# A total order of some 2,000 steps, laid out anew

**Profile.** One profiled execution on the slowest core, in us unless ns is written; L12 is line 12 of the kernel. 1 busy time (PEld: TensorE's weight loads), 2 busy tenths in 40 slices (PEclk: granted clock), 3 DMA queues, 4 the chain that ended last, 5 costly groups with the idle time before them and its releaser, 6 DMA issues.

```text
span 381.0 us, 9284 instructions; the slowest of 8 cores (375.2 to 381.0 us)
## 1 busy us (share of the span) xinstructions
PE 331.9 (87%) x3193; PEld 263.1 (69%) x3193; DVE 322.1 (85%) x833; ACT 284.1 (75%) x786; POOL 218.0 (57%) x313
## 2 busy tenths in 40 slices
...
## 3 DMA queue, kind: packets, MB, share of 16 engines
...
## 4 chain that ended last, share of the span: by engine, by line
DVE 43%; PE 23%; POOL 16%; issue 7%; DMA 6%; ACT 3%; SPq 2%; DVEq 0%; ACTq 0%; POOLq 0%
DVE KQ L955 9%; DVE vc L955 8%; POOL laneA L659 7%; POOL laneX L656 7%; DVE UP L1058 6%; DVE VQ L1138 3%; PE ring L1512 3%; DVE ssr L1035 3%; DMA ckq<-in_L_attn_conv_q_dram 2%; PE ring L1186 2%; PE ring L1494 2%; PE ring L1333 2%; DVE VQ L1106 1%; PE ring L1463 1%; DVE laneA L1153 1%
## 5 line engine op out<-in xcount | busy, mean ns | idle before, releaser
L629 POOL TENSOR_TENSOR gm<-gparts,mle 128x512 fp32r<-128x512 f32 x48 | 49.2, 1046 | 23.1 <-PE ring L1242 18.0
L659 POOL TENSOR_TENSOR laneA<-laneA,laneX 96x30 f32<-96x30 f32 (+14 forms) x105 | 57.4, 546 | 8.2
L656 POOL TENSOR_TENSOR laneX<-laneA 96x30 f32<-96x30 f32 (+14 forms) x105 | 55.4, 528 | 7.7
L955 DVE SCALAR_TENSOR_TENSOR vc<-ring,cvv,vc 128x255 f32<-128x255 f32 (+1 forms) x144 | 58.0, 471 | 1.6 <-ACT vc L786 1.4
L668 POOL TENSOR_TENSOR rO<-ov,mhalf 128x8 f32<-128x8 f32 x12 | 19.8, 1653 | 60.1 <-DVE ov L1121 59.8
L955 DVE SCALAR_TENSOR_TENSOR KQ<-ring,ckq,KQ 128x255 f32<-128x255 f32 (+2 forms) x126 | 50.7, 470 | 3.0 <-ACT KQ L754 2.6
L1058 DVE SCALAR_TENSOR_TENSOR UP<-ring,cj,decays 128x256 f32<-128x256 f32 x96 | 39.6, 476 | 5.9 <-PE ring L1298 4.5
L696 ACT ACTIVATE junk<-VQ 128x128 f32<-128x128 f32 x96 | 29.0, 307 | 5.5 <-issue 3.3
L1106 DVE SCALAR_TENSOR_TENSOR VQ<-ring,eG,VQ 128x256 f32<-128x256 f32 x48 | 20.4, 475 | 12.0 <-PE ring L1463 11.2
L810 ACT ACTIVATE VQ<-ring,sqk 128x128 f32<-128x128 f32 x96 | 27.3, 381 | 4.4 <-PE ring L1326 4.4
L1317 PE MATMUL ring<-xnT,wv 128*128 128x256 f32 x96 | 27.4, 417 | 2.2 <-ACT sq L775 1.1
...
## 6 DMA issues: line engine op xcount, KB each, us to landing
...
```

Source lines behind the costliest of these rows:

```text
L629: ins = nc.gpsimd.tensor_tensor(out=gm[:, n, :, :, :], in0=bc(gparts[:, n, :, 2 * a:2 * a + 2].rearrange("p t h -> p h t"), 3, P), in1=mle ...
L656: link(nc.gpsimd.tensor_tensor(t, A[:, 0:m, j:j + 1].broadcast_to([LANES, m, n]), A[:, j:j + 1, j + 1:BLK].broadcast_to([LANES, m, n]), AL ...
L659: link(nc.gpsimd.tensor_tensor(w, w, t, ALU.add))
L955: ins = nc.vector.scalar_tensor_tensor(acc[:, n, s:T], src[:, n * T:n * T + T - s], wt(n)[:, TAPS - 1 - s:TAPS - s], acc[:, n, s:T], ALU.m ...
```

**Starting point.**

| | before |
|---|---|
| time, median of 2 runs | 383.91 us (382.03 to 385.78) |
| profiled execution, time | 382.68 us |
| its span, slowest core | 381.0 us (cores: 375.2 to 381.0) |
| PE (TensorE) busy | 331.9 us, 87% |
| DVE (VectorE) busy | 322.1 us, 85% |
| ACT (ScalarE) busy | 284.1 us, 75% |
| POOL (GpSimd) busy | 218.0 us, 57% |
| chain that ended last, by engine | DVE 43%, PE 23%, POOL 16%, issue 7%, DMA 6% |

**Computes.**

```python
xn = _layernorm(x)
q = silu(conv(xn @ Wq)); k = silu(conv(xn @ Wk)); v = silu(conv(xn @ Wv))   # 4 taps
gk = -exp(A_log) * softplus(xn @ Wgk + dt_bias); beta = sigmoid(xn @ Wb + b_b)
def step(S, inp):                      # 256 tokens of a sequence
    S = S * exp(gt)
    delta = (vt - einsum(kt, S)) * bt
    S = S + einsum(kt, delta)
    return S, einsum(qt, S)
o = rmsnorm(o) * g_norm_weight * g * sigmoid(g)
x = x + o @ Wo + fp4_linear(silu(fp4_linear(xn, w_gate)) * fp4_linear(xn, w_up), w_down)
```

**Patch.** Only the string ORDER is another. It has the same steps; the functions that walk through it are the same. The steps that the prediction names, in the old and the new list ("..." for lines between):

```diff
 ORDER = """
...
-    VT.3.0 QN.2.1 QTr.3.1 VP.2.1 QKs.5.1 GR.0.1 QN.3.1 VTr.5.0 DDg.3.1 SSr.0.1 STORE.0.0 QTr.4.1 VTr.3.0 FW.2.0 QT.5.1
-    VP.4.1 XQ.0.0 QTr.5.1 CJ.0.1 GRr.1.1 GRr.0.1 VPr.2.1 QN.4.1 VPs.1.1 GR.1.1 GRr.2.1 QN.5.1 DD.3.1 TSTORE.0.0 KTr.0.0
-    XQr.0.0 GRr.3.1 DDg.4.1 VP.5.1 DDr.3.1 WT.0.0 DD.4.1 SSr.1.1 WTr.0.0 TFETCH.0.0 DDg.5.1 GR.3.1 DDr.4.1 CJ.1.1 MY.0.0
...
-    GRr.6.3 TFETCH.0.2 GR.5.3 QN.5.3 DDg.5.3 GRr.7.3 SSr.2.3 CJ.2.3 GRr.9.3 VP.1.3 VPr.1.3 DD.5.3 VP.2.3 DDr.5.3 GRr.8.3
-    MY.0.2 MYr.0.2 GRr.10.3 GRr.11.3 VPr.2.3 MY.1.2 MZ.0.2 LOUT.0.3 MY.2.2 MYr.1.2 VPt.1.3 MZ.1.2 MZr.0.2 MYr.2.2
-    MY2.0.2 MZ.2.2 MZr.1.2 HQ.0.2 MY2r.0.2 VPt.2.3 MX.1.2 OT.3.1 HQ.1.2 LLOAD.0.3 VPs.0.3 VP.4.3 MZ2r.0.2 OT.2.1 MZr.2.2
-    MY2r.1.2 E0.0.2 HQ.2.2 OTr.2.1 VPs.1.3 VPr.3.3 MX.2.2 VT.0.3 E0r.0.2 LANEP.0.3 HQ.3.2 WO.2.1 E0.1.2 VPs.2.3 MY2r.2.2
-    E0r.1.2 ES.0.2 VPt.3.3 OTr.3.1 ES.1.2 ESr.0.2 XQ0.0.3 VP.5.3 VTr.0.3 MZ2.2.2 VPs.3.3 KS.0.2 MZ2r.1.2 ESr.1.2 KS.1.2
...
-    AOr.0.2 VPt.5.3 KS.3.2 KTr.0.3 OT.5.1 AOr.1.2 LANEP.3.3 KSr.2.2 SQ.0.2 E0.4.2 KSr.3.2 XQ.0.3 OTr.5.1 XQr.0.3 LD.4.3
-    OTr.4.1 E1.2.2 HT.0.2 E0.5.2 LD.5.3 FU.1.3 E1r.2.2 LD.6.3 SQ.1.2 HTr.0.2 E0r.5.2 E1.3.2 E0r.4.2 FU.0.3 E1r.3.2
-    FUr.1.3 GP.1.2 FUr.0.3 ES.4.2 ESr.4.2 VPs.4.3 FUm.0.3 VPs.5.3 ES.5.2 WO.4.1 VT.1.3 AO.2.2 VTr.1.3 FUm.1.3 AOr.2.2
-    AO.3.2 WO.5.1 AOr.3.2 ESr.5.2 KS.4.2 KSr.4.2 SQ.2.2 YOr.0.1 OS.0.2 KS.5.2 GPr.1.2 VT.3.3 VT.2.3 E1.4.2 LD.7.3
...
+    VPs.0.1 GR.0.1 QN.3.1 VTr.3.0 KTr.0.0 LANEP.6.0 QKs.5.1 LANEP.7.0 QT.4.1 SSr.0.1 VP.2.1 VPr.2.1 DDg.3.1 CJ.0.1
+    XQr.0.0 VPs.1.1 GRr.0.1 FW.2.0 QTr.4.1 VP.3.1 GRr.1.1 VPr.3.1 GRr.2.1 VP.5.1 DD.3.1 GRr.3.1 QT.5.1 QTr.5.1 DDr.3.1
+    VP.4.1 DDg.4.1 WT.0.0 VPr.4.1 STORE.0.0 WTr.0.0 QN.4.1 DD.4.1 QN.5.1 TSTORE.0.0 SSr.1.1 VPr.5.1 TFETCH.0.0 CJ.1.1
+    SSr.2.1 GR.3.1 CJ.2.1 DDr.4.1 MY.0.0 MY.1.0 GRr.7.1 GRr.6.1 FETCH.0.0 MYr.0.0 MZ.0.0 DDg.5.1 MYr.1.0 MY.2.0 MZ.1.0
...
+    DDr.5.3 MY.0.2 MYr.0.2 GRr.10.3 MY.1.2 MZ.0.2 GRr.11.3 MYr.1.2 MY.2.2 XR.0.1 MZr.0.2 MZ.1.2 MY2.0.2 VPr.3.3 MYr.2.2
+    MZ.2.2 MZr.1.2 MY2r.0.2 MX.1.2 LOUT.0.3 OT.2.1 VPt.1.3 MZr.2.2 MZ2r.0.2 MY2r.1.2 HQ.0.2 OT.3.1 OTr.2.1 OTr.3.1
+    HQ.1.2 VPt.2.3 LLOAD.0.3 VPs.1.3 VP.4.3 VPr.4.3 WO.2.1 E0.0.2 WO.3.1 E0.1.2 E0r.0.2 MX.2.2 MZ2r.1.2 HQ.2.2 VT.0.3
...
+    KSr.3.2 E0.5.2 LD.4.3 E1.3.2 WO.5.1 SQ.0.2 ES.4.2 VT.1.3 HTr.1.2 E1.2.2 SQ.1.2 E0r.5.2 E1r.3.2 E1r.2.2 FU.1.3
+    ESr.4.2 LD.5.3 AO.2.2 HTr.0.2 FU.0.3 VTr.1.3 AO.3.2 AOr.2.2 ES.5.2 VPs.4.3 YOr.0.1 FUr.0.3 FUr.1.3 VPs.5.3 ESr.5.2
+    AOr.3.2 SQ.2.2 GS.0.3 FUm.0.3 LD.6.3 OS.0.2 KS.5.2 KS.4.2 KSr.4.2 LD.7.3 SQ.3.2 VT.3.3 GSr.0.3 VTr.3.3 GS.2.3
...
 """
```

More of the change, by code:

```diff
@@ L73 @@
-    VP.4.1 XQ.0.0 QTr.5.1 CJ.0.1 GRr.1.1 GRr.0.1 VPr.2.1 QN.4.1 VPs.1.1 GR.1.1 GRr.2.1 QN.5.1 DD.3.1 TSTORE.0.0 KTr.0.0
-    XQr.0.0 GRr.3.1 DDg.4.1 VP.5.1 DDr.3.1 WT.0.0 DD.4.1 SSr.1.1 WTr.0.0 TFETCH.0.0 DDg.5.1 GR.3.1 DDr.4.1 CJ.1.1 MY.0.0
-    MY.1.0 SSr.2.1 VPr.3.1 CJ.2.1 FETCH.0.0 MYr.0.0 GRr.6.1 MZ.0.0 MYr.1.0 MY.2.0 MZr.0.0 MZ.1.0 GRr.7.1 VPt.2.1 MYr.2.0
-    GR.2.1 MZr.1.0 GRr.5.1 VPr.4.1 GRr.4.1 DD.5.1 GR.4.1 GR.5.1 DDr.5.1 GRr.8.1 MY2.0.0 MZ.2.0 GRr.9.1 MY2r.0.0 GRr.10.1
-    GRr.11.1 VPr.5.1 MX.1.0 MZr.2.0 MY2r.1.0 VT.1.1 VPt.3.1 MZ2r.0.0 FU.0.0 FUr.0.0 E0.0.0 LN.0.2 E0r.0.0 MX.2.0
@@ L78 @@
[L78 to L112, removed]
@@ L113 @@
-    DDg.4.3 SSr.1.3 GR.3.3 VTr.4.2 QT.5.3 DDr.3.3 CJ.1.3 GRr.5.3 DD.4.3 QTr.5.3 FETCH.0.2 QN.4.3 GRr.4.3 GR.4.3 DDr.4.3
-    GRr.6.3 TFETCH.0.2 GR.5.3 QN.5.3 DDg.5.3 GRr.7.3 SSr.2.3 CJ.2.3 GRr.9.3 VP.1.3 VPr.1.3 DD.5.3 VP.2.3 DDr.5.3 GRr.8.3
-    MY.0.2 MYr.0.2 GRr.10.3 GRr.11.3 VPr.2.3 MY.1.2 MZ.0.2 LOUT.0.3 MY.2.2 MYr.1.2 VPt.1.3 MZ.1.2 MZr.0.2 MYr.2.2
-    MY2.0.2 MZ.2.2 MZr.1.2 HQ.0.2 MY2r.0.2 VPt.2.3 MX.1.2 OT.3.1 HQ.1.2 LLOAD.0.3 VPs.0.3 VP.4.3 MZ2r.0.2 OT.2.1 MZr.2.2
-    MY2r.1.2 E0.0.2 HQ.2.2 OTr.2.1 VPs.1.3 VPr.3.3 MX.2.2 VT.0.3 E0r.0.2 LANEP.0.3 HQ.3.2 WO.2.1 E0.1.2 VPs.2.3 MY2r.2.2
@@ L118 @@
-    E0r.1.2 ES.0.2 VPt.3.3 OTr.3.1 ES.1.2 ESr.0.2 XQ0.0.3 VP.5.3 VTr.0.3 MZ2.2.2 VPs.3.3 KS.0.2 MZ2r.1.2 ESr.1.2 KS.1.2
-    MZ2r.2.2 XQ0.1.3 VPr.4.3 KSr.0.2 OT.4.1 E0.2.2 E1.0.2 KSr.1.2 VPr.5.3 E0.3.2 E1r.0.2 E1.1.2 E0r.2.2 E0r.3.2 AO.0.2
-    ES.2.2 ES.3.2 XR.0.1 E1r.1.2 VPt.4.3 HT.1.2 LANEP.1.3 ESr.2.2 WO.3.1 ESr.3.2 KT.0.3 HTr.1.2 AO.1.2 KS.2.2 LANEP.2.3
-    AOr.0.2 VPt.5.3 KS.3.2 KTr.0.3 OT.5.1 AOr.1.2 LANEP.3.3 KSr.2.2 SQ.0.2 E0.4.2 KSr.3.2 XQ.0.3 OTr.5.1 XQr.0.3 LD.4.3
-    OTr.4.1 E1.2.2 HT.0.2 E0.5.2 LD.5.3 FU.1.3 E1r.2.2 LD.6.3 SQ.1.2 HTr.0.2 E0r.5.2 E1.3.2 E0r.4.2 FU.0.3 E1r.3.2
@@ L123 @@
-    FUr.1.3 GP.1.2 FUr.0.3 ES.4.2 ESr.4.2 VPs.4.3 FUm.0.3 VPs.5.3 ES.5.2 WO.4.1 VT.1.3 AO.2.2 VTr.1.3 FUm.1.3 AOr.2.2
-    AO.3.2 WO.5.1 AOr.3.2 ESr.5.2 KS.4.2 KSr.4.2 SQ.2.2 YOr.0.1 OS.0.2 KS.5.2 GPr.1.2 VT.3.3 VT.2.3 E1.4.2 LD.7.3
-    VTr.3.3 E1r.4.2 GP.5.2 GS.0.3 GPr.5.2 GS.2.3 KSr.5.2 GP.0.2 E1.5.2 VT.5.3 VTr.2.3 VT.4.3 GSr.0.3 SQ.3.2 GPr.0.2
-    OG.1.2 STORE.0.3 VTr.5.3 YO.0.2 KT.1.3 AO.4.2 TSTORE.0.3 OG.0.2 AOr.4.2 E1r.5.2 GP.3.2 OT.0.2 TFETCH.0.3 GP.4.2
-    GSr.2.3 VTr.4.3 SQ.4.2 KTr.1.3 GPr.3.2 AO.5.2 FETCH.0.3 OTr.0.2 AOr.5.2 OT.1.2 GP.2.2 GPr.4.2 HQ.0.3 WO.0.2 MY.0.3
@@ L128 @@
-    OTr.1.2 SQ.5.2 MYr.0.3 XR.0.2 GPr.2.2 MY.1.3 OS.1.2 MZ.0.3 MY.2.3 MYr.1.3 MZr.0.3 MZ.1.3 MYr.2.3 MY2.0.3 OS.2.2
-    OG.2.2 MZr.1.3 MZ.2.3 MY2r.0.3 MZr.2.3 MX.1.3 GS.1.3 MZ2r.0.3 E0.0.3 GSr.1.3 E0.1.3 E0r.1.3 WO.1.2 OG.3.2 ES.1.3
-    MY2r.1.3 E0r.0.3 OG.4.2 ES.0.3 ESr.0.3 ESr.1.3 MX.2.3 KS.1.3 KS.0.3 HQ.1.3 MY2r.2.3 MZ2r.1.3 MZ2.2.3 OG.5.2 KSr.0.3
-    OT.2.2 MZ2r.2.3 E0.2.3 E0.3.3 E1.0.3 E0r.2.3 KSr.1.3 E1.1.3 E0.4.3 HQ.2.3 ES.2.3 E0r.4.3 E1r.0.3 GS.3.3 E0.5.3
-    E0r.3.3 ESr.2.3 AO.0.3 ES.3.3 E1r.1.3 AO.1.3 OTr.2.2 AOr.0.3 ESr.3.3 KS.2.3 HQ.3.3 KS.3.3 GSr.3.3 HT.0.3 KSr.2.3
```

75 lines of the change are left out of this document (70 added, 5 removed).

**Outcome.** The edit cost 1.6% of the run time.

The changed kernel takes 389.69 us (median of 11 runs, 388.0 to 390.47) against 383.35 us (10 runs, 381.65 to 385.78) for the kernel before on the same chip: ratio 1.0157, 95% interval 1.0132 to 1.0183. It is slower by about 6 us.

What follows compares the result with a forecast made beforehand. It took as bounds VectorE, nearly saturated in the middle, one wait of all engines for batch 0's inverses, and a full TensorE at the end; 2 + 0.5 + 1.5 gave 4 us off 383.91, so 380 us, range 373 to 387.

Steps and rivals of the forecast that it cites:

- The first hole stays, with hardly any new work in it.: While batch 0's inverses travel: the 7.67 us that VectorE idles were to get hardly any new work.
- Nothing is added, so only idle time can change.: Whole kernel: the premise that a new order of the same work can change only the engines' idle time; no size given.
- The copy of the last batch's value products (VPr.3.3) stands ahead of an output transpose (OT.2.1) and gives back 2 us near 287 us.: From 280 to 315 us: ScalarE's earlier copy lets VectorE's taps start sooner; about 2 of 2.49 idle us come back.
- One product less ahead of VectorE's last piece of the inverses, half a us.: Last batch's lane pieces: one product of 0.53 us moves behind the last piece, winning half a us.
- The other moves shave a wait of some tenths each, 1.5 us.: Across four batches: the many remaining moves each shorten a wait by some tenths of a us, estimated at 1.5 us.
- The strongest other side, 389 us: Kernel's end: last inverses wait for output products and a silu, come 5 us later and delay the full TensorE tail; 389 us.

**Why the prediction was wrong.**

The main cause of the measured 6 us: the new order is worse in and just behind the first hole, the stretch up to about 122 us in which batch 0's triangular inverses travel through memory and every engine comes to wait. From batch 0's last decayed key products (UP, L1058) to its last addition to the outputs (L1114) it was 103.5 us before and 108.9 after, sums of the cores' medians: 5.4 us. Two things make it, and each hides part of the other.

One is the order itself. Behind the hole it makes VectorE wait for a silu, a key product and an output product: with the new order only from about 124 to 185 us of the list, at full clock, these three waits were 3.3 us on one core and the stage from batch 1's last UP to batch 0's outputs grew from 34.8 to 38.3 us. The other is TensorE's clock: from 100 to 130 us it was 0.83 to 1.00 on the eight cores before and 0.73 to 0.84 after. With 16 idle products added in the hole, five cores kept the full clock from 111 to 117 us, and the stage that holds the hole, from batch 0's last UP to batch 1's, fell from 72.8 to 69.6 us (68.7 before). But the old order loses to the clock as well. Cores alike in clock took 101.4 us before and 105.9 after (at 1.00, the latter with the idle products), or 104.0 before and 106.3 to 108.1 after (at 0.83 to 0.84). So of the 5.4 us the order is about 2.3 to 4.5 and the clock the rest, an estimate from five cores.

Taking the low clock out of the hole does not bring the time back: with the idle products the next stage grew from 36.1 to 38.6 us, the clock now fell at 123 to 128 us on seven of the eight cores, and the kernel took 392.26 us. Batches 2 and 3 add 1.3 and 2.3 us, of the latter 1.6 by one short VectorE operation that fell beside GpSimd's copy; the start had gained 1.3.

The steps, one by one:

- *The first hole stays, with hardly any new work in it.* It did not stay, it grew. VectorE's idle time and drawn-out operations from 89 to 130 us, and in the same work of the new order, rose from 7.8 to 12.1 us (mean of the cores). VectorE came to the hole ahead of the old order and ran out of work at 99.4 us instead of 103.7 (one core), and the weights it then needed came at 105.4 us as before: the lead was lost. On that core TensorE's own wait ahead of these weights ended 2.5 us earlier, but it then had four transposes more to run first, and its value products took 1.92 us instead of 1.03 at half clock. Later, batch 1's last key products stand behind 16 joins of batch 0 (MY2.0.0, 1.97 us on that core) that the old list has behind them. The prediction asked only what moves into the hole, and not what a lead ahead of it is worth, nor what stands in TensorE's list between its wait and the work that VectorE needs. The transfers of the inverses were issued 2.5 us earlier too, and yet the stage ended later.
- *Nothing is added, so only idle time can change.* Wrong as a premise. With as many instructions VectorE was busy 327.2 us instead of 322.1, TensorE 335.8 instead of 331.9 (slowest cores). Order changes durations: by the clock that TensorE is granted, and by what runs beside an operation. ScalarE even had three table loads fewer (29 instead of 32), and the kernel was slower all the same.
- *The copy of the last batch's value products (VPr.3.3) stands ahead of an output transpose (OT.2.1) and gives back 2 us near 287 us.* The mechanism was right, the size too large: VectorE's wait for it was 1.40 us on one core and 1.02 on the mean, and it is gone. But from the last UP to the end it is 105.0 us before and 105.2 after, so nothing of it reached the end. With the new order from about 275 us on alone, no gain showed either: ratio 1.0033 [1.0003, 1.0063], and that stage was 106.5 us.
- *One product less ahead of VectorE's last piece of the inverses, half a us.* Not seen in that same stage of 105.2 us.
- *The other moves shave a wait of some tenths each, 1.5 us.* This is the term that failed most: together they cost. The new order in the first quarter of the list alone, in the second or in the third gave ratios of 1.0064, 1.0133 and 1.0126. The first does shorten the start by 1.6 us and then loses 4.3.
- *The strongest other side, 389 us: the last batch's inverses, made to wait for output products, come late, and the full end with them.* The time came nearly true by luck, for another reason: the end, where this would show, lost 0.2 us.

The Trainium skill, "TensorE: Matmul & The Clock Gate", section "Part 1: The HAM clock gate", tells of a TensorE clock that a monitor of its activity halves and gives back, and of kernels that swing between the two. This trace agrees as to the two levels (0.50 or 1.00 in windows inside a stretch). On one core the clock from 111 to 121 us was 0.51 behind 9.74 busy us of 20 (from 80 to 100 us) with the new order, and 0.66 behind 14.29 with the old one.

What stays open. Why the fall comes on some cores and not on others is not explained: in the kernel before, cores without it in 111 to 118 us ended at 375 to 377 us, those with it at 377 to 381. In the kernel after, the two cores that end last (0 and 5, 387.9 and 387.8 us) are the two with half clock from 241 to 245 us (0.57 and 0.63), and their stage from batch 2's last UP to batch 3's takes 77.6 to 77.8 us instead of 75.8. With the idle products in the first hole six cores had such a stretch and took 76.6 to 78.0 us there, the two others 75.8 and 75.9; no run set this clock by itself. Nor did any run bring back the loss behind the hole: with the silu moved behind other work, with two operations put into the wait for the key product, and with the idle products, the moved silu and the moved short operation together, the stage from batch 1's last UP to batch 0's outputs was 36.0 to 39.2 us, with the old order 34.8. Which of the many moves make the order worse, beyond those named here, no run shows.
